# Attention and gated FFN: unit 0 started alone, with its first rows written by VectorE, and all FFN work moved into the loop

### What is the reference?

```python
xn = layernorm(x)
qkv = xn @ Wqkv.T + bqkv                     # q, k, v: 16 heads of 8
q, k = rms_norm(q, qn_w), rms_norm(k, kn_w)  # per head
attn = softmax(q @ k.T / sqrt(8))            # over 1024 keys of the same batch
s = (attn @ v) @ Wproj.T + bproj
h = silu(xn @ w_gate.T / 127) * (xn @ w_up.T / 127)   # 384 hidden
g = silu(h @ w_down.T / 127)
out = x + s * g
```

### What was edited?

Ahead of the loop, unit 0 is handled first. Its q and k of quad 0 are normalised, copied four times per channel, turned by TensorE and written straight into the rings as high and low parts by VectorE; unit 1's key rows for quad 0 follow in steps 2 and 3 of the loop. The other quads still pass through DRAM. Every unit's FFN now runs in the loop during its own unit, units 6 and 7 too. The qkv product of a tile is three matmuls in three steps, the down product twelve matmuls in twelve steps, the projection four in two steps, and the tanh of the gate three calls. x is turned into a ring of four slots a unit ahead; unit 1's bias is added by a matmul, and ScalarE copies its results out of PSUM. Two full workspaces alternate.

```diff
-POST_JOBS = [(2, "proj", 0)]
-PREP_JOBS = [(7, "qkv", 0), (8, "qkv", 1), (9, "qkv", 2), (10, "qkv", 3)]
-FFN_JOBS = [(4, "gate", 0), (5, "gate", 1), (6, "gate", 2), (12, "up", 0), (14, "up", 1), (16, "up", 2),
-            (26, "down", 0)]
-DOWN_STEPS = {20: 0, 22: 1, 24: 2, 26: 3}
...
+PIECES = {"gate": 1, "up": 1, "kD": 1, "kT": 1, "proj": T, "qkv": 3, "down": HC * T}
...
+PROJ = spread("proj", 0, (2, 2), 2)
+FIRST_PLAN = Plan([(2, "kD", 1, 0), (3, "kT", 1, 0)] + whole("gate", (4, 5, 6)) + whole("up", (8, 9, 10))
+                  + spread("down", 0, (2, 2, 1, 1, 1, 1, 1, 1, 1, 1), 11) + qkv_pieces(21, 2), (14, 16, 20),
+                  q_turn=12, x_turn=(27, 28, 29, 30), x_norm=26)
+GATES = [(0, "gate", 0, 0), (1, "gate", 1, 0)] + PROJ + [(4, "gate", 2, 0)]
+MIXED = GATES + qkv_pieces(5) + whole("up", (17, 18, 19)) + spread("down", 0, (1,) * 12, 20)
+SECOND_PLAN = Plan(MIXED, (6, 12, 38), rms=(17, 18, 19, 20, 21), k_turn=23, q_turn=13, x_norm=26,
+                   x_turn=(27, 28, 29, 30))
+PREP_PLAN = Plan(MIXED, (6, 12, 38), rms=(17, 18, 19, 20, 21), k_turn=22, q_turn=6, x_norm=10,
+                 x_turn=(11, 12, 13, 14))
+LAST_PLAN = Plan(GATES + whole("up", (6, 8, 10)) + spread("down", 0, (1,) * 12, 11), (6, 12, 16), q_turn=6)
+TANH_Y_GROUP, LAST_TANH_Y_GROUP, LAST_G2_STEP = 4, 50, 27
...
+            store_k(0)
+            store_q(0)
+            store_k(1)
+            sp.wait_ge(q_stored, Q_STORED)
+            sp.wait_ge(k_stored, 2 * K_STORED)
+            for q in range(1, QUADS):
+                load_k(0, q)
+                load_q(0, q)
...
+            def piece_of(name, arg, piece, i, jobs):
...
+                elif name == "qkv":
+                    if arg == 0 and piece == 0:
+                        pe.wait_ge(xT_ready, i + 1)
+                    last = qkv(i + 2, arg, misc_ap, slice(piece * D, (piece + 1) * D))
...
+                elif name == "down":
+                    t, c = piece // HC, piece % HC
+                    last = nc.tensor.matmul(misc[:, t * D:(t + 1) * D], gate[:, c, t * P:(t + 1) * P],
+                                            w_ffn[:, 2, c * D:(c + 1) * D], start=c == 0, stop=c == HC - 1)
...
             def score_step(n, i):
 
                 q, t = n // KT, n % KT
...
+                if i == 0 and q == 0:
+                    if t in (0, T):
+                        pe.wait_ge(first_rows, 2 if t == 0 else 3)
+                elif t == 0:
+                    pe.wait_ge(kq_loaded[q], kq_landed(q, i))
...
+            def gate_tanh(c, jobs):
+                act.wait_ge(free, jobs.filled("gate", c))
+                nc.scalar.activation(tanh_gate[:, c, :], gate[:, c, :], ACT.Tanh, scale=0.5).then_inc(gate_tanh_done, 1)
...
+            def to_rows(n, bank, dst):
+
+                part = tanh_gate[:, n, :]
+                nc.vector.tensor_scalar(part.bitcast(U32), part.bitcast(U32), HIGH_BITS, None, ALU.bitwise_and)
+                dve.drain()
+                col = 1 if n == 1 else 0
+                return nc.vector.scalar_tensor_tensor(dst.bitcast(F32R), bank, lower[:, col:col + 1], part,
+                                                      ALU.mult, ALU.subtract)
...
+            rms_of(first_ws)
+            norm_rows_of(1, first_ws, y[:]).then_inc(rows_ready, 1)
+            norm_rows_of(0, first_ws, tanh_y[:]).then_inc(rows_ready, 1)
+            dve.drain()
+            norm(1, first_ws).then_inc(kn_ready, 1)
+            norm(0, first_ws).then_inc(qn_ready, 1)
+            for n, dst in enumerate((k_ring[:, 0, 0:UNIT], q_ring[:, 0, :])):
+                dve.wait_ge(signed0, n + 1)
+                to_rows(n, first_qkv[n], dst).then_inc(first_rows, 1)
+            dve.wait_ge(weighted0, 1)
+            split(1, first_ws, k_split)
+            dve.wait_ge(qkv1_taken, T)
+            sum_squares_half(1, second_ws)
+            rms_of(second_ws, lambda columns: half(1, columns))
+            norm_rows_of(1, second_ws, y[:]).then_inc(rows_ready, 1)
+            dve.drain()
+            norm(1, second_ws).then_inc(kn_ready, 1)
+            dve.wait_ge(weighted0, 2)
+            split(0, first_ws, q_split)
```

More of the change, by code:

```diff
@@ L57 @@
 BLOCKS = UNIT // VW
+XT_SLOTS = 4
 LN_EPS = 1e-5
@@ L76, with spread @@
[L76 to L82, removed]
+PIECES = {"gate": 1, "up": 1, "kD": 1, "kT": 1, "proj": T, "qkv": 3, "down": HC * T}
+def spread(name, arg, counts, step):
+    out, piece = [], 0
+    for n, count in enumerate(counts):
+        out += [(step + n, name, arg, piece + k) for k in range(count)]
+        piece += count
+    assert piece == PIECES[name]
+    return out
@@ new lines, in whole, with qkv_pieces, __init__, at @@
+def whole(name, steps):
+    return [(step, name, arg, 0) for arg, step in enumerate(steps)]
+def qkv_pieces(step, first=1):
+    at = [step + max(0, n - first + 1) for n in range(3 * T)]
+    return [(at[3 * t + k], "qkv", t, k) for t in range(T) for k in range(3)]
+class Plan:
+    def __init__(self, pieces, gate_tanhs, rms=(), k_turn=None, q_turn=None, x_norm=None, x_turn=()):
+        self.pieces = pieces
+        self.gate_tanhs = dict(zip(gate_tanhs, range(HC)))
+        self.rms = dict(zip(rms, range(5)))
+        self.k_turn, self.q_turn, self.x_norm, self.x_turn = k_turn, q_turn, x_norm, x_turn
+        self.jobs = [(name, arg) for _, name, arg, piece in pieces if piece == PIECES[name] - 1]
+    def at(self, step):
+        return [(name, arg, piece) for n, name, arg, piece in self.pieces if n == step]
+    def done_at(self, step):
+        return [(name, arg) for name, arg, piece in self.at(step) if piece == PIECES[name] - 1]
@@ L85, with __init__ @@
+PREP_PLAN = Plan(MIXED, (6, 12, 38), rms=(17, 18, 19, 20, 21), k_turn=22, q_turn=6, x_norm=10,
+                 x_turn=(11, 12, 13, 14))
+LAST_PLAN = Plan(GATES + whole("up", (6, 8, 10)) + spread("down", 0, (1,) * 12, 11), (6, 12, 16), q_turn=6)
+TANH_Y_GROUP, LAST_TANH_Y_GROUP, LAST_G2_STEP = 4, 50, 27
+FIRST_Q_STEP, X2_STATS_STEP, X2_NORM_STEP = 7, 14, 16
+LATE_RMS, LATE_K_TURN = {4: (0, 1), 5: (2,), 6: (3,), 7: (4,)}, 9
+X_STATS_STEPS = (22, 23, 24)
 class Jobs:
[L87 to L90, removed]
+    def __init__(self, order, before):
+        self.order, self.before = order, before
@@ L98, in filled, with plan_of @@
         return self.before + self.order.index((name, arg)) + 1
[L100 to L111, removed]
+def plan_of(i):
+    return FIRST_PLAN if i == 0 else SECOND_PLAN if i == 1 else PREP_PLAN if i < UNITS - 2 else LAST_PLAN
+LAST_JOBS = Jobs([("proj", 0)], sum(len(plan_of(i).jobs) for i in range(UNITS)))
 def attention_ffn(nc, x, WqkvT, bqkv, WprojT, bproj, qn_w, kn_w, w_gateT, w_upT, w_downT, out, force_general=False):
@@ L238, in attention_ffn @@
-        ffn_filled = sem("ffn_filled")
-        ffn_free = sem("ffn_free")
+        first_qkv = [banks[:, t, :] for t in range(T)]
+        second_qkv = [banks[:, 4, :], banks[:, 5, :], heads_o[:], misc[:]]
+        filled = sem("filled")
+        free = sem("free")
+        sq_ready = sem("sq_ready")
+        rms_ready = sem("rms_ready")
+        qkn_ready = sem("qkn_ready")
+        k_split = sem("k_split")
+        q_split = sem("q_split")
+        k_stored = sem("k_stored")
+        q_stored = sem("q_stored")
@@ L245, in attention_ffn @@
         ffn_loaded = sem("ffn_loaded")
-        x_first = sem("x_first")
+        x_first = [sem(f"x_first{u}") for u in range(2)]
         x_rest = sem("x_rest")
@@ L301, in attention_ffn, with jobs_of, jobs_before @@
         block = ctx.enter_context(nc.Block())
+        def jobs_of(i):
+            return Jobs(plan_of(i).jobs, sum(len(plan_of(k).jobs) for k in range(i)))
+        def jobs_before(i):
+            return jobs_of(i - 1)
         def run_bodies(body):
-            before = N_FIRST
             for i in range(UNITS):
[L307 to L311, removed]
+                body(i, plan_of(i), jobs_of(i))
         def general_path(engine, run):
@@ new lines, in _, with body @@
+            store_q(0)
[5 more added lines that the diff above has]
+                load_q(0, q)
+            def body(i, plan, jobs):
+                if i > 0:
+                    store_out(i - 1)
+                if i == UNITS - 1:
+                    return
+                if i == 1:
+                    store_k(2)
+                store_q(i + 1)
+                sp.wait_ge(q_stored, (i + 2) * Q_STORED)
+                if i % 2:
+                    if i + 2 < UNITS:
+                        store_k(i + 2)
+                        sp.wait_ge(k_stored, (i + 3) * K_STORED)
+                    for q in range(QUADS):
+                        load_quad(i + 1, q)
+                else:
+                    for q in range(QUADS):
+                        if q == QUADS - 1 and 0 < i < UNITS - 2:
+                            store_k(i + 2)
+                        load_quad(i + 1, q)
@@ L553, in ffn_job @@
-            def ffn_job(name, arg, i, jobs):
```

(174 more changed lines are left out.)

688 lines of the change are left out of this document (339 added, 349 removed).

### What did one profiled run look like?

The page is one execution under the profiler, slowest core; times in us unless marked ns, Lnnn a source line. Parts: engine busy times, 40 slices in busy tenths (PEclk is TensorE's granted clock), DMA queues, the critical chain, the costliest instruction groups (busy, mean ns, idle before and its releaser), DMA issues.

```text
span 590.3 us, 9738 instructions
## 1 busy us (share of the span) xinstructions
PE 506.0 (86%) x3532; PEld 156.6 (27%) x3532; DVE 312.0 (53%) x840; ACT 497.0 (84%) x531; POOL 64.2 (11%) x161
## 2 busy tenths in 40 slices
PE   0969899989998899989998899989999888888883
PEld 0436222322222222322222222322232211121111
DVE  5886548785682738735593738736594200020002
ACT  0203799998999899998899899998999999999992
POOL 3540011000220011000130011000130000000000
PEclk9998999999999999999999999999999999999997
DMA  7038100420016200320016200230015300010000
GB/s 216 3 137 302 62 1 1 144 72 18 2 72 231 72 2 1 133 83 18 2 70 213 85 9 2 96 118 19 1 58 201 118 19 19 18 37 2 1 0 21
DMA packets 25698, 39.53 MB, mean 67 GB/s; under 512 B 2224, under 2 KB 11312, under 8 KB 25648
## 3 DMA queue, kind: packets, MB, share of 16 engines
q1 hardware_dynamic: 24064, 37.75, 18.8%
q10 hardware_dynamic: 1584, 1.12, 0.6%
HBM read 20.00 MB, written 18.87 MB: 66 GB/s over the span
## 4 chain that ended last, share of the span: by engine, by line
PE 45%; ACT 27%; DVE 13%; issue 12%; DVEq 1%; DMA 1%; ACTq 0%; POOL 0%
ACT probs L783 26%; PE heads_o L690 17%; PE scores L677 11%; PE misc L559 7%; PE misc L567 5%; DVE a_xT L859 4%; PE misc L545 4%; DVE a_xn L831 1%; DVE heads_t L958 1%; DVE post_room L954 1%; PE misc L575 1%; DVE post_room L973 1%; DMA norm_rows<-in_kn_w 1%; DVEq L864 0%; DVE rs_t L838 0%
## 5 line engine op out<-in xcount | busy, mean ns | idle before, releaser
L783 ACT ACTIVATE probs<-scores 128x1024 f32<-128x1024 f32 x512 | 480.0, 1054 | 37.5 <-PE scores L677 36.7
L690 PE MATMUL heads_o<-probs,v_ring 128*32 128x512 f32 x2048 | 272.8, 604 | 37.5 <-ACT probs L783 31.7
L677 PE MATMUL scores<-q_ring,k_ring 32*128 32x512 f32 x1024 | 129.5, 495 | 11.0 <-ACT probs L783 3.7
L677 PEld LDWEIGHTS scores<-q_ring,k_ring 32*128 32x128 f32 x1024 | 49.1, 181 | 229.2 <-ACT probs L783 201.4
L958 DVE STREAM_TRANSPOSE heads_t<-heads_o 128x512 f32<-128x512 f32 x32 | 22.9, 716 | 121.4 <-PE heads_o L690 121.4
L690 PEld LDWEIGHTS heads_o<-probs,v_ring 128*32 128x32 f32 x2048 | 40.7, 107 | 129.9 <-ACT probs L783 87.1
L859 DVE STREAM_TRANSPOSE a_full<-a_sq 32x128 f32<-32x128 f32 x192 | 58.0, 302 | 3.0
L559 PE MATMUL misc<-a_xT,w_ffn 128*128 128x512 f32 x72 | 40.5, 644 | 7.3 <-DVE post_room L973 5.3
L464 POOL TENSOR_TENSOR a_sq<-a_qk 128x1024 f32<-128x1024 f32 x6 | 11.4, 1895 | 248.5 <-DVE v_all L903 248.5
L567 PE MATMUL misc<-w_ffn,gate 128*128 128x128 f32 x192 | 31.4, 308 | 3.8 <-DVE gate L934 3.8
L489 POOL COPY v_ring<-v_all 128x32 f32<-128x32 f32 x128 | 22.5, 227 | 83.6 <-PE heads_o L690 77.6
(11 more groups left out here) (87 smaller groups left out, 254.6 us busy)
## 6 DMA issues: line engine op xcount, KB each, us to landing
q_ring<-q_rows SPq DMA_DIRECT2D x32, 256.0 KB, 4.7
k_ring<-k_rows SPq DMA_DIRECT2D x16, 512.0 KB, 5.5
q_rows<-a_parts SPq DMA_DIRECT2D x14, 512.0 KB, 3.8
k_rows<-a_parts SPq DMA_DIRECT2D x14, 512.0 KB, 3.7
x_all<-in_x SPq DMA_DIRECT2D x8, 256.0 KB, 7.5
out<-joined_x SPq DMA_DIRECT2D x8, 256.0 KB, 2.3
k_rows<-post_room SPq DMA_DIRECT2D x2, 512.0 KB, 3.9
q_rows<-post_room SPq DMA_DIRECT2D x2, 512.0 KB, 8.8
```

What stands on the lines that cost most here:

```text
L677: last = nc.tensor.matmul(scores[:, (g + j // 2) % SRING, j % 2, :], k_ring[rows, q, t * P:(t + 1) * P].bitcast(F32R), q_ring[rows, q, :]. ...
L690: last = nc.tensor.matmul(heads_o[j * VW:(j + 1) * VW, :], v_ring[:, q, t, j, :], probs[:, (2 * n + j // 2) % PRING, j % 2, :], start=t == ...
L783: nc.scalar.activation(probs[:, g % PRING, :, :], scores[:, (i * GROUPS + g) % SRING, :, :], ACT.Exp, scale=SCORE_SCALE).then_inc(probs_re ...
```

### What were the times without the change?

| | |
|---|---|
| time, median of 3 runs | 591.3 us (590.13 to 591.46) |
| profiled execution, time and span | 592.06 us, 590.3 us |
| busy TensorE, ScalarE, VectorE | 86%, 84%, 53% |
| exponentials (L783) | 512, busy 480.0 us |
| granted TensorE clock, mean | 0.987 |
| DMA traffic, 20 to 40 us and 40 to 60 us | 27 GB/s, 317 GB/s |
| TensorE, 202 to 269 us, busy: products with v (L690), scores (L677), gate and up (L559), down (L567), qkv (L545), projection (L575) | 34.1, 16.2, 6.8, 3.7, 3.7, 1.2 us |

### What happened to the run time?

The kernel now needs 0.9% more time.

The kernel after takes 597.33 us (median of 8 runs, 593.95 to 606.49), the kernel before 591.39 us beside it. The ratio is 1.009, with a 95% interval of 1.007 to 1.011: the change makes the kernel 0.9% slower. The profiled execution is the longest of the eight, 606.49 us with a span of 604.7 us, so its totals overstate the loss, and the clock of TensorE is lower in it than in the others (0.955, where they have 0.968 to 0.981).

A forecast was written before the change was run, and what follows sets the result against it. It took a serial chain before the first exponential, nearly balanced ScalarE and TensorE in steady units, and ScalarE in the last two as bounds. 591.3 - 17 + 2 - 11 + 7 = 572 us, range 558 to 584.

The forecast's parts named there:

- an earlier start: Ahead of the first exponential: halved arithmetic and no DRAM trip for the first quad, net 17 us gained.
- fewer stalls in the loop: In five steady units: smaller qkv and down pieces take 2.7 of ScalarE's 4.8 us of idle away per unit.
- five steady units: Loop units: 2.7 us less idle, 0.45 us more tanh, so 2.2 us gained a unit, 11 in all.
- The head start: Start of unit 0: first exponential at about 33 us, where it stood at 56.18 us.
- its return: Unit 0: head start partly given back, as unit 1's keys come before quad 1 at 54.5 us; net gain 17 us.
- the rest of unit 0: Unit 0 in the loop: the matmuls it gains there cost 2 us.
- The size of a piece: In the loop's steps: a qkv or down piece takes about 0.31 us (3.7 us over 12), roughly fitting a step's slack.
- strongest way to a slower kernel: Every step: heads, scores and a piece fill TensorE to 1.88 us, units take 68 us, total 596; slower had chance 0.05.
- The last two units: Units 6 and 7: their own FFN adds 2.6 us of tanh and about 1 of stalls each, 7 us together.
- the sum had 15: Through unit 0: 17 us of net gain from the earlier start, less 2 us for matmuls added in the loop.

### Why the prediction of a faster kernel was wrong

The prediction was 572 us (558 to 584), faster with a chance of 0.93. It measured 597.3 us against 591.4 before, a ratio of 1.009 (1.007 to 1.011). The mechanisms that it counted on, an earlier start and fewer stalls in the loop, do work. It left out waits that the new schedule makes.

**The main cause is the late key rows at the three batch boundaries.** The keys of a batch are complete when its second unit is prepared. The new schedule turns and splits those keys in steps 22 to 25 of 32, in unit 1 in 23 to 26 (it was steps 17 to 19), since the pieces of the qkv product, one matmul in each step, now run up to step 16. In the trace the split ends at 314.9 us, the store lands at 320.9, the load at 325.0. TensorE waits 3.1 us for it, at the other two boundaries 2.5 and 2.2 us. Units 3 and 5, which begin with no such wait, took 65.4 us each in the same execution, units 2 and 4 70.8 and 71.7. With quad 0 of these batches loaded from the first batch's rows, which were there long before, and all else unchanged, the kernel took 586.5 us: 10.8 us less, and 0.9% faster than the kernel before. These waits decide the sign. The step of the prediction that failed is this: it gave five steady units 2.2 us of gain each, with no term for a unit that begins a batch, and looked at when rows come in unit 0 only.

**Each such stop also costs clock.** After the stop at 321 us TensorE's granted clock went to 0.50, which is 1.2 GHz, for 6.8 us. Unit 4, which met both, took 71.7 us; with the wait alone it took 68.2, with neither 65.8. The kernel before has 1.00 in every unit; the kernel after has a mean of 0.955 to 0.981, depending on the execution, and its times spread from 593.95 to 606.49 us where the kernel before spreads from 590.13 to 592.36. How much of the median is clock is not settled. With matmuls issued in the idle time, the falls at the boundaries were gone, but the median moved by 1.5 us only, within the noise. In the trace of that kernel units 2, 4 and 6 were together 7.6 us longer than with the rows early. That is what the waits cost alone, and it leaves about 3 of the 10.8 us to the clock. The mean clocks of the executions nearest the median give a like estimate, the span times what the clock lacks to 1: 15.5 us for the kernel after (0.974 of 595.4 us) and 11.7 for the kernel with the rows early (0.980 of 584.7 us). The Trainium skill, TensorE: Matmul & The Clock Gate, in Part 1, The HAM clock gate, says that the gate follows how busy the array has been lately, and that its phase is not tied to the start of the kernel, so that the same kernel meets it differently from run to run. The spread here agrees with that: eight executions of one program had mean clocks between 0.955 and 0.981.

**The head start was right, and its return was undersized.** The prediction put the first exponential at 33 us and quad 1 of unit 0 at 54.5 us; they came at 35.2 and 57.2. It misread where quad 1 started before the change: it took 56.2 + 15 = 71.2 us, while the trace has 76.5, as quad 0 with its tanh took 20.4 us. So the gain at quad 1 was 19.3 us and not 17, which by luck covers a part of the miss. For the rest of unit 0 it allowed 2 us more than before. Its other three quads took 58.1 us where those of the kernel before took 48.1. What it missed is not work on TensorE but VectorE's order. With the rows brought early, TensorE still stood for 2.7 us early in quad 1, because VectorE first had to compute the RMS factors of unit 1's q and only then transposed the heads that block a PSUM bank. With the rows early at the boundaries and in unit 0 and without the LayerNorm sums of the later units the kernel took 584.1 us; with that RMS chain left out as well it took 578.1, and unit 0 was 68.4 us long, as before. Two of these parts were also tried alone and hardly showed. Bringing unit 0's rows early by itself gave 603.4 us, 6 us more than the kernel after: unit 0 was as long as with late rows (79.5 and 80.2 us), as the RMS chain stood right behind them, and the rest of the 6 us isn't explained. Leaving out the sums by itself gave 1.6 us. Leaving out the RMS chain by itself was not tried.

**Four of the five steady units were nearly right.** The prediction had them at 64.8 us each (67.0 less 2.2). Without the late rows units 2 to 5 take 65.5. It said that the pieces (the qkv and down products, one matmul in a step) fit into the slack of a step and take away 2.7 us of ScalarE's waits for scores, which were 4.8. They are 2.6 us now, so 2.2 went. With the pieces grouped again as before, in the same steps, the kernel took 603.3 us, 6 more, and a unit without late rows 66.9 us instead of 65.4. The size of a piece was wrong: divided out of a group it is 0.31 us, alone it is 0.42 in the chain, and qkv costs TensorE 5.9 us in a unit and not 3.7. It fits all the same, since products with v and scores take 0.99 and 0.43 us of the chain in such a step, less than the 1.07 and 0.51 that the prediction had from their busy times: 1.85 us a step against ScalarE's 1.89. The fifth steady unit, unit 1, was wrong: it took 68.0 us with the rows early and 69.4 in the kernel at 578.1 us, not 64.8. There TensorE waits 2.3 or 2.4 us for a gate product of VectorE. In the latter kernel VectorE is busy for 52 us of that unit, and in later units of the former for 41. That was read from traces and not tried. The prediction's strongest way to a slower kernel had TensorE full with pieces, each unit at 68 us and the time at 596 us. The measured 597.3 is near that by coincidence. In the profiled execution units 2 to 5 took 68.3 us on average, but as two of 65.4 and two of over 70: the late rows and the falls made them so, with the very same pieces in all four.

**The last two units were undersized.** The FFN added to units 6 and 7 was put at 7 us. They take 66.8 and 62.4 us where they took 59.3 and 58.4, 11.5 us more, in the kernel with early quad 0 rows and again in the one at 578.1 us. A part of it is one stop in unit 6, where the first down matmul waits 2.4 us for VectorE's last gate product and the clock falls (0.97 for the unit). This too was read from traces and not tried.

The books, against 572 us: 10.8 us for the batch boundaries, 8.4 for unit 0 (586.5 to 578.1 us, measured together), and 6 us that are left at 578.1. Those are a balance. By the windows of that kernel unit 1 is 4.6 us over its forecast, units 2 to 5 are 2.9 over (262.1 against 4 x 64.8) and the last two 4.5. The other way go 5.6 us at the end of unit 0, which comes 20.6 us earlier than before the change where the sum had 15, and 1.3 us behind the last exponential. Together these are 5 of the 6 us.

### What carries over to other kernels?

When work is spread evenly over a loop, trace each product to its last consumer, through its store and load: spreading moves the end of a chain later, and here five steps of delay cost 10.8 us, more than the smoothing gave (1.5 us in each of four units). A stall on one engine often hides another right behind it, so an ablation that shows nothing doesn't clear its suspect; look in the trace for what TensorE waits for next, and take both away. And ask of every engine's order what it holds up: a chain of small operations ahead of the one operation that frees a bank costs what the whole chain takes.

### What did the runs show of the hardware?

A 128x128 f32 product that stands alone among others took 0.42 us in the chain; in a group of like ones it took 0.31 us of busy time (3.7 us for twelve). The granted clock fell to 1.2 GHz at 324.4 us of the kernel after, though TensorE had not been fully idle: it had waited 3.1 us for rows and been busy for 0.97 of the last 3.4. The clock stayed there for 6.8 us, 6.12 of them busy, and the fall cost unit 4 3.5 us (71.7 against 68.2 with the wait alone). With matmuls issued into such waits the clock stayed at 2.4 GHz through them.
